# Layer 1's products of a graph network made in slots inside layer 0's sums

### What is the reference?

```python
def _rgcn_conv(x, src, dst, et, basis, comp, root, bias):
    W = einsum('rb,bio->rio', comp, basis)          # 8 matrices of 128 x 128
    xw = einsum('ni,rio->nro', x, W)                # the products: node x relation
    msgs = xw[src, et]                              # one row of 128 for each edge
    seg = dst * N_REL + et
    summed = segment_sum(msgs, seg, num_segments=N_NODES * N_REL)
    cnt = segment_sum(ones, seg, num_segments=N_NODES * N_REL)
    mean = summed / maximum(cnt, 1.0)[:, None]
    agg = mean.reshape(N_NODES, N_REL, HIDDEN).sum(axis=1)
    return agg + x @ root + bias

for l in range(2):
    h = relu(_rgcn_conv(h, src, dst, edge_type, basis[l], comp[l], root[l], bias[l])) + h
out = layernorm(x + h)
```

### What does the change do?

Layer 1's products and root products are made in slots. A slot takes the next window whose sums are complete, or, if there is none, a dummy block behind the last node. Up to batch 192 there is a slot after every second batch, in the last 16 batches there are two after each, and after the loop come as many as the worst order of edges could need: 128 slots in the loop, 202 in all. Each slot's column is made on the chip at the start and is loaded into registers. For a slot VectorE makes the new nodes, TensorE multiplies them (banks 4 and 5, root product in bank 6), and ScalarE copies and stores them from three staging buffers. Layer 1's gathers wait until the last slot with real nodes has landed, its sums until all slots are done. The sums use two pairs of PSUM banks in turn, where before there were three.

```diff
+    SLOT_BUFS = 3
+    SPARSE = 192
+    DENSE = 2
+    slot_batch = [b for b in range(1, SPARSE, 2)] + [b for b in range(SPARSE, BATCHES) for _ in range(DENSE)]
+    IN_LOOP = len(slot_batch)
+    DUMMY = WINDOWS
+    COMPLETE_AT_LEAST = [min(WINDOWS, max(0, b * BATCH - (TILES - 1))) for b in slot_batch]
+    SLOTS = max([WINDOWS] + [i + 1 + WINDOWS - c for i, c in enumerate(COMPLETE_AT_LEAST)])
...
-        PB = 3
+        PB = 2
...
             for L in layers:
-                for q in range(STAGES):
-                    pool.wait_ge(L.stored[q], 16 * stored_count(q))
+                if L.n == 0:
+                    pool.wait_ge(slots_out, 16)
+                    for q in range(STAGES):
+                        pool.wait_ge(L.stored[q], 16 * stored_count(q))
+                else:
+                    pool.wait_ge(layers[0].weighted, BATCHES * BATCH)
+                    _, needed = nc.values_load_multi_w_load_instructions(
+                        slot_col[SLOTS:SLOTS + 1, :].rearrange("s a -> a s"), ...)
+                    pool.wait_ge(slot_landed, needed[0] & COUNT_BITS)
+                    pool.nop(nofuse=True)
                 turn(L, 0)
...
+        def last_slots(slots_of):
+            for j in range(IN_LOOP, SLOTS, BATCH):
+                slots_of(BATCHES, j, min(BATCH, SLOTS - j))
...
+            def keep_slots(b, first, n, known=None):          # ScalarE
+                L = layers[1]
+                cols = slot_columns(mybir.EngineType.Activation, first, n)
+                for k in range(n):
+                    j, (q, turn) = first + k, buffer_of(first + k, known)
+                    if known or j >= SLOT_BUFS:
+                        act.wait_ge(L.stored[q], turn * 16)
+                        act.sem_inc(slot_landed, 1)
+                    for half in range(2):
+                        act.wait_ge(L.multiplied, j * 2 + half + 1)
+                        s.activation(slot_stage[q][:, half * 512:(half + 1) * 512], bank[4 + half][:], ACT.Copy
+                                     ).then_inc(L.staged, 1)
+                    act.wait_ge(L.root_made, j + 1)
+                    s.activation(aggT[:, bass.ds(cols[k], WIN)], bank[6][:, 0:WIN], ACT.Identity,
+                                 bias=biasT[:, L.n:L.n + 1]).then_inc(L.agg_ready, 1)
+                    act.wait_ge(L.staged, j * 2 + 2)
+                    act.dma_start(products[1].rearrange("(n r) f -> n (r f)", r=RELS)[bass.ds(cols[k], WIN), :],
+                                  slot_stage[q]).then_inc(L.stored[q], 16)
...
+            over_batches(act, lambda b, u, late: weigh_batch(layers[0], b, u, late), keep_slots)
+            last_slots(keep_slots)
...
+            def multiply_slots(b, first, n, known=None):      # TensorE
+                L = layers[1]
+                for k in range(n):
+                    j, (q, turn) = first + k, buffer_of(first + k, known)
+                    late = known or j >= 1
+                    pe.wait_ge(h_made, j + 1)
+                    for half in range(2):
+                        if late:
+                            pe.wait_ge(L.staged, j * 2 - 1 + half)
+                        t.matmul(bank[4 + half][:], hnew[:, q], W[:, 1, half * 512:(half + 1) * 512],
+                                 start=True, stop=True).then_inc(L.multiplied, 1)
+                    if late:
+                        pe.wait_ge(L.agg_ready, j)
+                    t.matmul(bank[6][:, 0:WIN], rootW[:, 1, :], hnew[:, q], start=True, stop=True).then_inc(L.root_made, 1)
...
+            def new_nodes(b, first, n, known=None):           # VectorE
+                cols = slot_columns(mybir.EngineType.DVE, first, n)
+                dve.wait_ge(layers[0].added, b * BATCH)
+                for k in range(n):
+                    j, (q, turn) = first + k, buffer_of(first + k, known)
+                    if known or j >= SLOT_BUFS:
+                        dve.wait_ge(layers[1].agg_ready, j - (SLOT_BUFS - 1))
+                    w = bass.ds(cols[k], WIN)
+                    v.scalar_tensor_tensor(hnew[:, q], aggT[:, w], 0.0, hT[:, w], ALU.max, ALU.add)
+                    v.scalar_tensor_tensor(hT[:, w], aggT[:, w], 0.0, hT[:, w], ALU.max, ALU.add).then_inc(h_made, 1)
```

More of the change, by code:

```diff
@@ L52, in build @@
     UNROLL = 6
+    SLOT_BUFS = 3
+    SPARSE = 192
+    DENSE = 2
+    assert SPARSE % UNROLL == 0 and UNROLL // 2 == SLOT_BUFS and SPARSE < BATCHES
+    slot_batch = [b for b in range(1, SPARSE, 2)] + [b for b in range(SPARSE, BATCHES) for _ in range(DENSE)]
[3 more added lines that the diff above has]
+    SLOTS = max([WINDOWS] + [i + 1 + WINDOWS - c for i, c in enumerate(COMPLETE_AT_LEAST)])
+    assert SLOTS > IN_LOOP and BATCHES * BATCH - (TILES - 1) >= WINDOWS
+    NODES = (WINDOWS + SLOT_BUFS) * WIN
     def width(c):
@@ L67, in build @@
     counts = nc.dram_tensor("counts", (TILES, R), F32).ap()
-    products = [nc.dram_tensor(f"products{n}", (N * RELS, H), F32).ap() for n in range(LAYERS)]
+    products = [nc.dram_tensor(f"products{n}", ((N, NODES)[n] * RELS, H), F32).ap() for n in range(LAYERS)]
+    slot_col = nc.dram_tensor("slot_col", (SLOTS + 1, 1), I32).ap()
     idxT = nc.dram_tensor("idxT", (R, TILES), I32).ap()
@@ L80, in sem @@
             return ctx.enter_context(nc.semaphore(name))
-        hT = sb("hT", [P, N])
-        aggT = sb("aggT", [P, (WINDOWS + 1) * WIN])
+        hT = sb("hT", [P, NODES])
+        aggT = sb("aggT", [P, NODES + WIN])
+        hnew = sb("hnew", [P, SLOT_BUFS, WIN])
+        third = sb("third", [P, RELS * H])
         ring = sb("ring", [P, RING * P])
@@ L157, in build @@
         et_all = ring[:, at + TILES:at + 2 * TILES].bitcast(I32)
-        assert at + 2 * TILES <= RING * P
+        at += 2 * TILES
+        complete_i = ring[0:1, at:at + IN_LOOP].bitcast(I32)
+        slots = ring[0:1, at + IN_LOOP:at + IN_LOOP + 5 * SLOTS].rearrange("a (k j) -> a k j", k=5)
+        at += IN_LOOP + 5 * SLOTS
+        slot_i = ring[0:1, at:at + SLOTS + 1].bitcast(I32)
+        need = ring[0:1, at + SLOTS + 1:at + SLOTS + 2]
+        assert at + SLOTS + 2 <= RING * P
+        slot_stage = [S[:, 0, :], S[:, 1, :], third[:]]
         diag = spare[:, 0:8 * P].rearrange("p (k c) -> p k c", c=P)
@@ L182, in build @@
         sched_ready, tables_out = sem("sched_ready"), sem("tables_out")
+        cols_in, slots_ready, slots_out = sem("cols_in"), sem("slots_ready"), sem("slots_out")
+        h_made, slot_landed = sem("h_made"), sem("slot_landed")
         bounds_to_pe, bounds_from_pe, init_kept = sem("bounds_to_pe"), sem("bounds_from_pe"), sem("init_kept")
@@ L228, in stores, with over_batches @@
             return sum(moves(c) for c in range(k, upto, 4))
-        def over_batches(eng, body):
+        def over_batches(eng, body, slots_of=None):
             for b in range(UNROLL):
                 body(b, b, b >= 2)
-            turns = BATCHES // UNROLL
+                if slots_of and b % 2:
+                    slots_of(b, b // 2, 1)
+            turns = (SPARSE if slots_of else BATCHES) // UNROLL
             with eng.Fori(1, turns) as i:
@@ L237, in over_batches, with buffer_of, slot_columns @@
                     body(i * UNROLL + u, u, True)
+                    if slots_of and u % 2:
+                        slots_of(i * UNROLL + u, i * SLOT_BUFS + u // 2, 1, (u // 2, i))
             for b in range(turns * UNROLL, BATCHES):
                 body(b, b % UNROLL, True)
+                if slots_of:
+                    slots_of(b, slot_batch.index(b), DENSE)
+        def last_slots(slots_of):
+            for j in range(IN_LOOP, SLOTS, BATCH):
+                slots_of(BATCHES, j, min(BATCH, SLOTS - j))
+        def buffer_of(j, known):
+            return known or (j % SLOT_BUFS, j // SLOT_BUFS)
+        def slot_columns(engine, j, n):
+            _, cols = nc.values_load_multi_w_load_instructions(
+                slot_col[bass.ds(j, n), :].rearrange("s a -> a s"), engines=[engine],
+                min_val=0, max_val=(DUMMY + SLOT_BUFS - 1) * WIN, skip_runtime_bounds_check_because=TRUE_BY_SCHEDULE)
+            return cols
         def by_pool(L, c):
@@ L263, in tiles_of @@
             return range(c * (CH // P), min(NODE_TILES, (c + 1) * (CH // P)))
-        T_BANKS = ((4, 5, 6, 7), (0, 1, 2, 3, 4, 5))
+        T_BANKS = (4, 5, 6, 7)
         LEAD = 8
@@ L315, in _ @@
                 g.dma_start(step_col.rearrange("(g p) a -> p (g a)", p=P), scol[:]).then_inc(tables_out, 16)
+                pool.wait_ge(tables_out, 48)
+                g.dma_start(complete_i[:, 0:SPARSE // 2],
+                            step_col.rearrange("(b s) a -> a b s", s=2 * BATCH)[:, 0:SPARSE // 2, BATCH]).then_inc(cols_in, 16)
+                g.dma_start(complete_i[:, SPARSE // 2:SPARSE // 2 + BATCHES - SPARSE],
+                            step_col.rearrange("(b s) a -> a b s", s=BATCH)[:, SPARSE:BATCHES, 0]).then_inc(cols_in, 16)
             pool.wait_ge(pairs_ready, 1)
@@ L329, in _ @@
```

(85 more changed lines are left out.)

### What does the profiler show before the change?

One profiled execution on the slowest core, in us unless ns is written; L12 is line 12 of the kernel. 1 busy time (PEld: TensorE's weight loads), 2 busy tenths in 40 slices (PEclk: granted clock), 3 DMA queues, 4 the chain that ended last, 5 costly groups with the idle time before them and its releaser, 6 DMA issues.

```text
span 4401.7 us, 53285 instructions
## 1 busy us (share of the span) xinstructions
PE 2119.4 (48%) x8413; PEld 1694.6 (38%) x8413; DVE 1674.0 (38%) x4647; ACT 1418.7 (32%) x4065; POOL 3017.8 (69%) x3194
## 2 busy tenths in 40 slices
PE   7984444434444434444498444343344444434336
PEld 4453333333333333333344333333333333333336
DVE  6624333333333333333311333333333333333336
ACT  6662222222222222222266222222222222222225
POOL 0167777777777777777702777777777777777775
PEclk9985555555555555555599555555555555555557
DMA  6932222222222222222175222222222222222214
GB/s 227 311 107 53 53 53 53 53 53 53 53 53 53 53 53 53 53 53 53 51 281 204 54 54 53 53 53 53 53 53 53 53 53 53 53 53 53 53 53 136
DMA packets 180986, 337.44 MB, mean 77 GB/s; under 512 B 64632, under 2 KB 104616, under 8 KB 180932
## 3 DMA queue, kind: packets, MB, share of 16 engines
q0 software_dynamic: 101488, 209.20, 18.2%
q1 hardware_dynamic: 53472, 114.78, 7.2%
q10 hardware_dynamic: 25972, 12.87, 1.1%
HBM read 225.40 MB, written 111.23 MB: 76 GB/s over the span
## 4 chain that ended last, share of the span: by engine, by line
POOL 55%; issue 32%; PE 8%; DMA 3%; DVE 1%; ACT 1%; POOLq 0%; ACTq 0%; DVEq 0%; SPq 0%
POOL ring L332 55%; PE bank L623 7%; DMA ring<-products,idx 1%; DMA products<-ring 1%; DMA S<-x 1%; POOLq L348 0%; DVE aggT L888 0%; ACT relnorm L482 0%; PE bank L736 0%; DVE W L278 0%; PE bank L737 0%; PE bank L713 0%; PE bank L598 0%; ACT S L577 0%; DMA ring<-products,idx_rest 0%
## 5 line engine op out<-in xcount | busy, mean ns | idle before, releaser
L332 POOL DMA_INDIRECT ring<-products,idx x3000 | 2831.2, 944 | 1113.8 <-issue 907.4
L713 PE MATMUL bank<-onehot,rows 128*128 128x128 f32 x6656 | 1622.4, 427 | 2227.3 <-ACT rows L548 2170.0
L713 PEld LDWEIGHTS bank<-onehot,rows 128*128 128x128 f32 x6656 | 1428.8, 320 | 2421.2 <-issue 2261.3
L548 ACT ACTIVATE rows<-ring,relnorm 128x128 f32 x3328 | 1049.1, 389 | 2796.1 <-SPq L435 2530.0
L888 DVE TENSOR_TENSOR aggT<-aggT,bank 128x128 f32 x3328 | 953.5, 287 | 1376.2 <-PE bank L713 1044.8
L878 DVE TENSOR_TENSOR onehot<-bank,relnorm 128x512 f32<-128x512 f32 x832 | 572.7, 689 | 1223.0 <-issue 916.9
L623 PE MATMUL bank<-W,hT 128*128 128x512 f32 (+1 forms) x784 | 345.7, 600 | 10.8 <-ACT ring L503 6.0
L503 ACT ACTIVATE ring<-bank 128x512 f32<-128x512 f32 x392 | 233.3, 597 | 122.1 <-PE bank L623 111.3
L623 PEld LDWEIGHTS bank<-W,hT 128*128 128x128 f32 (+1 forms) x784 | 149.0, 192 | 193.2 <-issue 180.8
L332 POOL DMA_INDIRECT ring<-products,idx_rest x126 | 118.9, 944 | 38.4 <-issue 38.4
L312 POOL DMA_DIRECT2D tile_step<-sched_i x1 | 0.9, 872 | 84.1 <-DVEq L857 84.1
(11 more groups left out here) (119 smaller groups left out, 383.7 us busy)
## 6 DMA issues: line engine op xcount, KB each, us to landing
products<-ring SPq DMA_DIRECT2D x194, 512.0 KB, 2.6
ring<-products,idx POOLq DMA_INDIRECT x3000
S<-x ACTq DMA_DIRECT2D x24, 256.0 KB, 4.4
onehot<-x ACTq DMA_DIRECT2D x24, 256.0 KB, 3.9
out<-S SPq DMA_DIRECT2D x24, 256.0 KB, 3.6
ring<-products,idx_rest POOLq DMA_INDIRECT x126
idx<-idxT SPq DMA_DIRECT2D x60, 25.0 KB, 1.8
onehot<-basis SPq DMA_DIRECT2D x2, 512.0 KB, 6.1
```

Source lines behind the costliest of these rows:

```text
L332: g.indirect_dma_start(out=ring[0:R, slot * P:(slot + 1) * P], out_offset=None, in_=products[L.n], in_offset=bass.IndirectOffsetOnAxis(ap= ...
L548: s.activation(rows[0:R, u % 2 * BATCH + k, :], ring[0:R, bass.ds(v[2 * k + 1], P)], ACT.Copy, scale=relnorm[0:R, 1, bass.ds(b * BATCH + k ...
L713: last = t.matmul(bank[2 * (u % PB) + k // 4][:, k % 4 * P:(k % 4 + 1) * P], rows[0:R, at, :], onehot[0:R, at, :], start=True, stop=True)
```

### What were the times without the change?

| | us |
|---|---|
| measured, median of 3 | 4404.99 |
| the profiled execution's own time | 4404.03 |
| its span in the trace | 4401.7 |
| GpSimd busy | 3017.8 (69%) |
| TensorE busy, matmuls | 2119.4 (48%) |
| VectorE busy | 1674.0 (38%) |
| ScalarE busy | 1418.7 (32%) |

### What was expected?

GpSimd's gathers were taken to pace the sums, with a gap of some 190 us between the layers; a lead of 70 to 75 tiles, about 90 us, gave 4405 - 90 = 4315 us, range 4265 to 4365.

### Did it help?

Faster: a run takes 1.7% less time than it did.

The changed kernel takes 4330.84 us (median of 8 runs, 4329.02 to 4336.47) against 4405.08 us before (8 runs, 4401.48 to 4408.31): a ratio of 0.9833, 95% interval 0.9822 to 0.9844, or 74 us less. The profiled execution took 4329.5 us and has a span of 4327.6 us.

The account below looks back on a forecast made before the run.

Parts of the forecast that it names:

- the gathers' head start: Between the layers: at about 2405 us the new kernel is 70 to 75 tiles ahead of the old, about 90 us.
- the gathers set the pace of the sums and the slots hide under them: Sums of either layer: 1.25 us a tile on GpSimd; two batches last 18.8 us, and a slot's work barely fits.
- a slowdown to 4520 us: Loop: two batches and a slot last 21 us, 96 slots lose 210 us; chance of slower 0.06.
- the ring: Before layer 1's sums: gathers from about 2245 us fill 90 to 95 tiles, 118 us, by 2363, then stop.
- the dummy slots block layer 1's sums but not its gathers: Behind the loop: 73 dummies run before layer 1's sums, its gathers need not wait; 74 slots take about 170 us.
- the slot's price: Behind the loop: 2.2 to 2.4 us a slot on ScalarE, with a register load of about 2.4 us every eight slots.
- The stop with a full ring: Before layer 1's sums: gathers stop from 2363 us until weighing begins near 2405.
- the end of layer 0's sums: Last 16 batches, two slots each: layer 0's sums end some 35 us late, near 2230 us.
- a batch with two slots: Last 16 batches: ScalarE and VectorE need 11 to 12 us against 9.4.
- The first gather of layer 1: Between the layers: layer 1 gathers from about 2245 us, after layer 0's sums end near 2230.
- the preparation of the slots hides at the start: Start of the kernel: preparing the slots hides under the stores of layer 0's products.

### Why was the prediction right, and a little too high on the gain?

The prediction was 4315 us (4265 to 4365), faster; 4330.8 us was measured, a gain of 74 us where 90 were forecast.

**The main cause.** The kernel is as long as GpSimd's gathers plus the time in which GpSimd stands still. Before, it stood 185.5 us between the layers; after, 79.3 us until layer 1's last real slot has landed and 31.7 us with a full ring, 111.0 together. The difference of 74.5 us is the measured 74.2. With the products still inside layer 0's sums but the gathers held back until all slots were done, the kernel took 4446 us, slower than before. So with 74 slots behind the loop the gain comes from the gathers' head start, and moving the products alone is not enough. It is enough without the dummy slots: with three slots behind the loop the gathers started when the slots were done, with no head start over them, and the kernel took 4300 us.

**That the gathers set the pace of the sums and the slots hide under them** was right for the sparse part. A gather takes 944 ns before and after, and layer 0's last gather starts 1.8 us later than before (2194.9 against 2193.1 us), although two batches and a slot had only 18.8 us. The forecast gave a slowdown to 4520 us a small chance, and nothing of it came: from 1000 to 2000 us ScalarE still waited 175.5 us for gathers, where it had waited 658.2 us before, so the slots took most of the slack and not all. What delay there was at the end of the sums, the ring took up: it holds 100 tiles, 125 us of gathers. Two pairs of PSUM banks instead of three, in the kernel before with nothing else changed, measured 4403.5 us against 4402.2.

**That the dummy slots block layer 1's sums but not its gathers** was right, and so was the size: 2.2 to 2.4 us a slot were forecast and 2.18 measured, 161 us for 74. That the slot's price came out so close is in part luck: a register load for 8 slots was put at 2.4 us and took 1.0, and ScalarE's waits for TensorE, 0.4 to 0.6 us in a slot, were not in the sum. The stop with a full ring was put at about 42 us and was 31.7. With three slots behind the loop instead of 74 that stop vanished and the kernel took 4300 us.

**The term that was mis-sized is the end of layer 0's sums.** The prediction had them end 35 us late, at 2230 us; they ended at 2263.7, 60 us later than in the kernel before. Two things in it were wrong. The smaller: it counted from 2195.5 us as the old end of the sums, from a row that is only one piece of the chain. In the kernel before the last matmuls of the sums end at 2200.3 us and the last add at 2203.4, which is 8 us later (and the last gather, which it had landed at 2185.6 us, starts at 2193.1). The larger: it summed ScalarE's and VectorE's own work for a batch with two slots, 11 to 12 us, with no wait in it. Measured were 12.7 us. ScalarE's own part of such a batch is 8.8 us, less than forecast, but it also stands for 4.3 us, waiting for TensorE to finish the sums and the first product of the slot, and TensorE waits for the next weighing in turn. A part of the wait, about 1 us, is TensorE's lower clock (estimate, from a batch at a higher clock in which ScalarE waited 3.3 us). 15 intervals of 3.3 us above the 9.4 us of the gathers are 50 us, and the sums already were about 10 us late at the first of them (2067.0 us against 2197.6 - 15 x 9.4 = 2056.6). What a sum of busy times leaves out are these waits for hand-over. The first gather of layer 1 therefore came at 2275 us instead of 2245, and weighing began at 2430 instead of 2405.

**That the preparation of the slots hides at the start** was right: layer 0's first gather starts at 242.6 us after the change and at 243.0 us before.

**Two smaller terms eased it.** Weighing began 25 us later than forecast and not 34, because the slots behind the loop took 161 us and not 170. And the ring took 100 tiles before GpSimd stopped, not 90 to 95. So at 2432 us, when it went on, the new kernel had 100 tiles where the old one had (2432.0 - 2379.5) / 1.25 = 42: 58 tiles ahead, 73 us. The forecast had 70 to 75 tiles. The sum closes: 90 us, less 25 for the later weighing, and 6 to 12 more for the fuller ring, is the measured gain of 74 within its rounding.

**What the dense part and the dummies cost.** With one slot each in the last batches and no dummies, the kernel took 4252 us, 149 us under before, and GpSimd stood still for 30.6 us. Against the changed kernel the two give 75 us together, by the differences to the runs before. Alone, the dummies give 27 us. One slot each alone, with the register loads of the slots behind the loop kept as fast as in the changed kernel, gives 8 us (4327 us), though the first stop shrinks by 47 us (79.3 to 32.3): fewer slots in the loop are more behind it, so the full ring's stop grows from 31.7 to 64.3 us. The gathers' start and the end of the slots are two bounds, and the second comes into force when the first is moved.

### What carries over to other kernels?

When a serial stage is moved under a loop that another engine paces, look for what the pacing engine does with the freed time: as long as the next consumer is held up by other work, its head start is worth no more than the buffer in front of the next consumer (here 100 tiles, 125 us), and work left between that buffer and its consumer, even padding, comes back as a stop. Size the loop's extra work by the whole circle of waits between the engines in one turn, not by the busy time of its fullest engine. And sum the pacing engine's stops before and after: here they gave each of six results within 8 us.

### What did the runs show of the hardware that was not expected?

A register load of 8 consecutive 4-byte values took 1.0 us where the groups began at slot 128 of the table, and 3.2 to 3.8 us where they began at slot 106. Starting the groups at 112 instead, with the same slots, brought the loads back to 1.0 us and the kernel from 0.9907 to 0.9811 of the time before. Shorter groups narrow it down: 4 values from slot 192 took 0.48 and 0.52 us (ScalarE, VectorE), 6 values from slot 106 took 2.51 and 2.46 us, and, in the kernel with three slots behind the loop, 3 values from slot 128 took 1.24 and 1.29 us. In these traces a group whose start and length are multiples of four took about 0.5 us for each four values, and the other groups of two or more values 0.4 to 0.5 us for each value. No run was made to test this rule, and other boundaries fit the groups of 8 as well.

The Trainium skill, "DMA: Bandwidth & Descriptors", section "Latency and other measured facts", gives a register load a floor of about 600 ns. The traces have medians near it, 0.65 us on ScalarE and 0.73 us on VectorE over all loads from the table of slots, most of them of one value, but the shortest took 0.46 us, so it is no floor here. The Trainium skill, "Runtime: NRT & Kernel Launch", section "Instruction fetch mechanics", puts a load at about 200 ns a register; here it was 0.13 us a value for 8 values from slot 128 and 0.42 us from slot 106, so the measurement decides, and there is no one price per value.

A pause of TensorE of 3.2 us behind such a load was followed by four matmuls at twice their time (3.75 us against 1.95), while in the changed kernel, whose pauses in the slots are about 1 us, the granted clock from 2300 to 2400 us was 1.00. So the slower register load was paid twice: the eight slots of a group took 3.8 us more (8 x (2.65 - 2.18)), of which the load itself is 2.4 us. That the rest is the lower clock is argued from the timeline; no run held the clock and slowed the load.
